# Two of nine weight fusions done inside the node stage instead of the causal stage

## The edit

Fusions 7 and 8 leave the work list of the causal stage. Its blocks 0 to 3 now take 1, 2, 1 and 1 fusions and two (now 5 and 6) follow the last block, where it was 1, 2, 2 and 2, and two (7 and 8) behind. Fusion 7 stands in slot 8, the first of node 2, and fusion 8 in slot 12, the first of node 3, each between the key projection and the value projection. Their weights rotate through the three buffers of the slots. The first loads of keys and values wait for the bias group of fusion 6 instead of fusion 8.

```diff
@@ slot_fill
     if n >= 2:
-        out += kn1 + stk + vh[:5] + cvt + wo[:2] + weave(ready + late, wo[2:])
+        fuse = prep(7) if s == 8 else prep(8) if s == 12 else []
+        out += kn1 + stk + fuse + vh[:5] + cvt + wo[:2] + weave(ready + late, wo[2:])
@@ work_order
-    todo = list(range(9))
-    for qb, count in enumerate((1, 2, 2, 2)):
+    todo = list(range(7))
+    for qb, count in enumerate((1, 2, 1, 1)):
@@ Plan.__init__
-            many = 4 if key[0] in ("wql", "wol", "pa", "pb") else 3
+            many = 4 if key[0] in ("wql", "wol") or key[0] in ("pa", "pb") and key[1] < 7 else 3
@@ sync_program, first loads of keys and values
-                        sy.wait_ge(S["p_rg"], no[("pb", 8)])
+                        sy.wait_ge(S["p_rg"], no[("pb", 6)])
```

## The program it belongs to

```python
x = layernorm(x + causal_attention(x))          # 8 heads, 2048 tokens, 1024 features
nodes = {-1: x}                                  # the graph, c = 0..5
for c in range(6):
    q = ew[c, 0] * (nodes[in_q] @ We[eq] + be[eq])
    k = ew[c, 1] * (nodes[in_k] @ We[ek] + be[ek])
    v = ew[c, 2] * (nodes[in_v] @ We[ev] + be[ev])
    # inside mha: qh = q @ Wq[c], kh = k @ Wk[c], vh = v @ Wv[c]
    nodes[c] = act_w[c] * mha(q, k, v, Wq[c], Wk[c], Wv[c], Wo[c]) + q
x = layernorm(x + layernorm(nodes[5], ln_g, ln_b))
```

## The kernel as it stood

| what | value |
|---|---|
| median of 3 runs | 4156.05 us (4151.76 to 4365.86) |
| profiled execution, its own time | 4150.12 us |
| its span on the slowest core | 4149.0 us |
| spans of the eight cores | 4125.8 to 4149.0 us |
| TensorE matmul busy | 3874.8 us, 93% |
| ScalarE busy | 1898.0 us, 46% |
| VectorE busy | 1788.6 us, 43% |
| chain that ended last | TensorE 87%, DMA 4%, VectorE 4% |

### Profiler output for the unedited kernel

How to read it: one execution, slowest core, us unless ns; L and a number is a source line. 1 busy time by engine, 2 the same in 40 slices (tenths; PEclk the granted TensorE clock), 3 DMA queues, 4 the chain that set the end, 5 groups by cost and what they waited for, 6 DMA issues and landing times.

```text
span 4149.0 us, 65531 instructions; the slowest of 8 cores (4125.8 to 4149.0 us)
## 1 busy us (share of the span) xinstructions
PE 3874.8 (93%) x20848; PEld 1604.5 (39%) x20848; DVE 1788.6 (43%) x3148; ACT 1898.0 (46%) x1977; POOL 41.5 (1%) x82
## 2 busy tenths in 40 slices
PE   5899998889999999999999999999999999998883
PEld 2333343334443334444444444444444444443331
DVE  3444554423443433444344434443443344336656
ACT  1345300164554265554555555555555555566661
POOL 0000000000000000000000000000000000000000
PEclk8899999999999999999999999999999999999996
DMA  8876795747656457655565575657645745543331
GB/s 140 187 165 152 162 218 130 185 145 214 199 165 208 155 183 229 205 173 205 204 213 178 193 234 187 183 185 223 194 170 183 224 163 173 176 157 131 123 116 61
DMA packets 175918, 735.32 MB, mean 177 GB/s; under 512 B 15626, under 2 KB 65546, under 8 KB 139442
## 3 DMA queue, kind: packets, MB, share of 16 engines
q1 hardware_dynamic: 83954, 402.20, 27.5%
q0 software_dynamic: 10144, 130.70, 16.3%
q10 hardware_dynamic: 81504, 198.22, 15.7%
HBM read 702.37 MB, written 163.58 MB: 209 GB/s over the span
## 4 chain that ended last, share of the span: by engine, by line
PE 87%; DMA 4%; DVE 4%; issue 3%; ACT 1%; DVEq 0%; SPq 0%; ACTq 0%; POOL 0%; POOLq 0%
PE psR L665 50%; PE psS L804 16%; PE psC L820 15%; PE psM L830 4%; DMA kh<-ST 1%; PE psS L726 1%; PE psR L673 1%; DMA Wr<-ffn_Wk 1%; DVE NB L985 1%; DMA fus<-ST 1%; PE psC L740 1%; DMA KV<-kh 0%; DVE ctxf L1084 0%; DMA Wr<-attn_wqT 0%; DVE SRC L1005 0%
## 5 line engine op out<-in xcount | busy, mean ns | idle before, releaser
L1161 ACT ACTIVATE Pb<-psS,negC 128x1024 bf16<-128x1024 f32 x1536 | 1665.7, 1112 | 1552.2 <-PE psS L804 1253.2
L804 PE MATMUL psS<-QH,KV 128*128 128x512 bf16 x3072 | 920.7, 381 | 26.4 <-ACT Pb L1161 16.2
L820 PE MATMUL psC<-Pb,KV 128*128 128x512 bf16 x3072 | 917.5, 380 | 14.5 <-DVE ctxf L1063 14.1
L820 PEld LDWEIGHTS psC<-Pb,KV 128*128 128x128 bf16 x3072 | 298.5, 98 | 385.8 <-issue 36.2
L804 PEld LDWEIGHTS psS<-QH,KV 128*128 128x128 bf16 x3072 | 270.4, 98 | 436.6 <-issue 178.2
L665 PE MATMUL psR<-ctxn,Wr 128*128 128x512 bf16 x1536 | 364.7, 382 | 5.3 <-DVE ctxn L1088 5.2
L665 PE MATMUL psR<-SRC,Wr 128*128 128x512 bf16 x1536 | 360.1, 380 | 7.2 <-DMA SRC<-x1b 6.6
L665 PE MATMUL psR<-NB,Wr 128*128 128x512 bf16 x1536 | 358.7, 379 | 6.3 <-DVE ST L870 2.4
L665 PE MATMUL psR<-qE,Wr 128*128 128x512 bf16 x1536 | 358.2, 379 | 5.5 <-DVE qE L1110 2.4
L1053 DVE CAST ST<-psR 128x512 bf16<-128x512 f32 x192 | 132.8, 692 | 430.8 <-PE psR L665 405.5
L1101 DVE SCALAR_TENSOR_TENSOR NB<-qR,sc_sb,psR 128x512 bf16<-128x512 bf16 x160 | 119.6, 748 | 353.1 <-PE psR L665 353.1
(11 more groups left out here) (144 smaller groups left out, 2461.4 us busy)
## 6 DMA issues: line engine op xcount, KB each, us to landing
Wr<-cvt SPq DMA_DIRECT2D x68, 2048.0 KB, 9.0
KV<-kh ACTq DMA_DIRECT2D x190, 512.0 KB, 4.8
KV<-vh ACTq DMA_DIRECT2D x376, 256.0 KB, 4.7
Wr<-fus SPq DMA_DIRECT2D x36, 2048.0 KB, 9.4
kh<-ST SPq DMA_DIRECT2D x24, 1024.0 KB, 17.6
vh<-ST SPq DMA_DIRECT2D x24, 1024.0 KB, 16.4
qR<-qsp SPq DMA_DIRECT2D x24, 1024.0 KB, 13.5
qsp<-qE SPq DMA_DIRECT2D x22, 1024.0 KB, 12.0
```

The costliest lines, as they stand in the source:

```text
L804: mm = te.matmul(out=psS[:, (i % 2) * 1024 + h * 512:(i % 2) * 1024 + h * 512 + 512], lhsT=Kr[U % 2][:, kt * 128:(kt + 1) * 128], rhs=qh4[ ...
L820: mm = te.matmul(out=psC, lhsT=Vr[U % 2][:, kt, :], rhs=Pf[:, i % 9, h * 512:(h + 1) * 512], start=(kt == 0), stop=(kt == 15))
L1161: ac.activation(out=Pf[:, i % 9, :], in_=psS[:, (i % 2) * 1024:(i % 2) * 1024 + 1024], func=AF.Exp, bias=negC[:, 4 + s, u:u + 1], scale=1. ...
```

## Measured

The kernel needs nearly the same time, 0.38% more.

The changed kernel takes 4171.88 us (median of 7 runs, the fastest 4167.14 us), the kernel before 4156.05 us. Disturbed runs left out, the ratio is 1.0038 with a 95% interval of 1.0023 to 1.0052: 16 us slower, by little but clearly. The profiled execution took 4171.01 us.

A forecast was written before the change was run, and what follows sets the result against it. The prediction took TensorE to bound the node stage and the exponentials to set a floor near 2.7 us a causal step. Cost 58 us less 49 us returned gave 9 us slower: 4165 us, range 4145 to 4188 us.

The forecast's parts named there:

- The cost in the node stage: Node stage: TensorE busy 199.1 of 200 us; 32 groups at 1.73 us plus 3 us for bias groups add 58 us.
- The loads into three buffers: Node stage: the new weight loads should fit the three buffers, though a stall of some us is possible.
- Block 2: Causal query block 2, 24 steps: one fusion goes, steps mostly fall from 4.43 to about 2.9 us, returning some 23 us.
- the exponentials' floor: Causal stage: ScalarE's 2.42 us of exponentials a step keep any step from falling below near 2.7 us.
- Block 3: Causal query block 3, 32 steps: many reach the floor, about 3.6 to 2.8 us a step, returning some 26 us.
- the 49 us forecast as given back: Causal stage: total return expected from query blocks 2 and 3 losing one fusion each, 49 us.
- the stretch behind: After the causal stage: two fusions still stand there and shape the entry into node 0 as before.
- The strongest way to the other side: Causal blocks stay bound by TensorE, groups there cost more than 1.73 us; 66 us come back, time 4148 us.

## Review

### Why the prediction was right, and where its terms were off

The prediction was 4165 us, within 4145 to 4188 us: some 58 us of cost in the node stage, 49 us given back by the causal stage. Measured were 4171.88 us and +16 us instead of +9.

**The main cause of the loss.** The 29.4 us of TensorE work of a fusion (16 groups of 1.73 us and 1.75 us for the bias) was moved twice, from a place where part of it was hidden to one where nothing is. In the node stage slot 8 went from 139.7 to 168.5 us and slot 12 from 139.7 to 169.1 us; with the slots behind them about 60 us were added. The causal stage gave back only 27.5 us in block 2, 12.5 us in block 3 and 5.8 us up to the end of slot 0, together 46 us.

**The cost in the node stage was right.** The step was: TensorE is busy 199 of 200 us there, each group pushes all behind it by 1.73 us, two fusions make 58 us. Measured: 1.73 us a group in slot 8, about 60 us in all. The loads into three buffers did fit, as forecast: in slot 8 no wait for a weight is among TensorE's waits, and the slots grew by the matmuls alone.

**Block 2 was under-estimated.** The step put some of its steps at the exponentials' floor and its return at 23 us; it was 27.5 us, and 28.0 and 27.2 us with the exponentials cut down. So block 2 is hardly bound by ScalarE even with one fusion: the projections of block 3 stand between its steps too and fill them.

**Block 3 was over-estimated, and this is the term that failed.** The step was: steps fall from an average of 3.6 to about 2.8 us, some 26 us. Measured: 117.7 to 105.2 us for 32 steps, 3.68 to 3.29 us each, 12.5 us. The mechanism, a floor set by the exponentials, was the right one; the error was to take an average step down to the floor, when many steps stood on it already. The prediction itself read steps with one group at 2.71 to 3.02 us and put the floor near 2.7 us; taking the only group from such a step can return next to nothing. Eight steps of block 3 lost their only group, 13.8 us of matmuls, and went from 22.1 to 20.0 us together. TensorE's wait for the exponentials in the block rose from 2.3 to 8.9 us.

That the exponentials are the cause is shown by cutting them down in both kernels. Taken for half of the columns off the diagonal, block 3 gave back 19.7 us, and with 64 columns everywhere 23.6 us; the eight steps returned 3.3 and 7.6 us instead of 2.1. So 11 of the 17 us that block 3 kept (29.4 less 12.5) go with the exponentials. Part of these is the clock: what the groups' matmuls took beyond 0.216 us each rose by 3.8 us with the change (2.7 to 6.5 us), and by 0.4 us with 64 columns (2.4 to 2.8 us). At the clock's full level a group of eight took 1.89 us, near the end of block 3 in the changed kernel 3.42 us. That the clock fell with the waits is seen; that the waits made it fall is likely, not shown.

**What the other 6 us are.** About 1.6 us are book-keeping: the bias group of the block's last fusion, 1.75 us on TensorE, began 0.2 us ahead of the block's end before and 2.3 us ahead of it now, so that its saving stands in the next stretch, whose 5.8 us contain it. The rest lies in the same eight steps: even with 64 columns they returned 7.6 us and not 13.8, since the four score matmuls of a step without a group are spread over 0.99 us. These pieces are estimates from the traces. With the whole exponentials they add to 17.1 us (11.7 in the eight steps, 3.8 clock, 1.6 book-keeping) against the 16.9 kept, with 64 columns to 8.2 (6.2, 0.4 and 1.6) against 5.8, so they hold to within 2 or 3 us. The remaining 4 us of the stretch up to slot 0 go with 3 us less waiting of TensorE for VectorE's copies into the buffer of the stores (35.8 to 32.5 us) and were not taken apart.

**Part of the closeness is luck.** Of the 49 us forecast as given back, block 3 fell short by 13.5 us; block 2 gave 4.5 us more, and 5.8 us came from the stretch behind, for which the prediction put down nothing.

**The strongest way to the other side** was that the causal blocks stay bound by TensorE and return 66 us. Block 2 did stay so, and still returned no more than the 29.4 us of the fusion; block 3 did not.

**A test of single moves misled in its total.** With block 2's fusion alone moved the ratio to the kernel before was 1.0048 and not 1.001, though block 2 returned 25.9 us and block 3 did not change: an odd number of moved fusions shifts the buffer rotation, and node 0's first weight came 13 to 17 us late. Another rotation removed that wait and brought one of 41 us on a store. With block 3's fusion alone moved the ratio was 1.0046, with the same wait for the weight in it. The change as made moves two fusions and keeps the rotation in step, and neither of these waits is in its trace. What one moved fusion costs in all, with the entry to node 0 undisturbed, was not measured.

### What to carry to other kernels

Work that fills gaps is worth moving only if it is not hidden where it stands, and that is read block by block and step by step: one fusion less returned 27.5 us in the one block and 12.5 us in the next. Don't take the average step down to the other engine's pace. Count the steps that stand at that pace already: of eight that lost their only group, worth 13.8 us, 2.1 us came back. When one load is added to or taken from a rotation of buffers, look at the next stage's first load and stores: here one fusion moved alone made the stretch up to the end of slot 0 18 us longer (block 2's) or 5 us longer (block 3's), and another rotation 28 us longer, where the two together made it 6 us shorter.

### What the runs showed of the hardware

The granted clock fell where TensorE had short waits. In the changed kernel's block 3 TensorE stood for 0.21 us before single score matmuls, and the clock near the end of the block fell; the last stretch of the block in the kernel before and in the kernel after:

```profile
440.00:464.60 24.60, 23.66 (x185) 8.60 (x182) 13.91 (x25) 16.25 (x33) 1.46 (x3) 1.00 0.11 43
```

```profile
400.00:425.50 25.50, 21.69 (x195) 7.80 (x194) 10.43 (x19) 14.76 (x30) 1.07 (x2) 0.79 0.14 21
```

A mean of 0.79 lies between the two levels, 1.2 and 2.4 GHz, so part of the stretch ran at the lower one: eight matmuls took 3.42 us there and 1.89 us elsewhere. TensorE was busy for 85% of it (21.69 of 25.5) and 96% before. With fewer waits for the exponentials in the changed kernel, block 3's clock was higher: 0.86 with 8.9 us of them, 0.88 with 4.1 us (half of the columns), 0.91 with 1.0 us (64 columns). In the run that moved block 3's fusion alone, cores with the same instructions took 105.2 us at a clock of 0.87 and 109.9 us at 0.83. The Trainium skill, in "TensorE: Matmul & The Clock Gate", section "A second HAM failure mode: psum-queue depth-cycling", says that frequent very short idle times between groups of matmuls can make the clock swing between its two levels and cost throughput. The trace agrees in kind, with 37 waits of at most 0.8 us in block 3 and the clock at 0.86; no run here varied those waits alone.
